# A transformer layer with eight experts: adding expert rows into the output by scatter, instead of result tables and a closing pass

## What was changed

`ydram` and the closing pass are dropped. In the attention stage SyncE stores the rows of `xall` of each sequence to `out` as soon as they are final, and loads the sequence's `gb` into the payload `pl`, so that a queue row holds 128 features, weight, token number and the 128 values of `gb` (258 values in place of 130). In the block loop VectorE multiplies by weight and `gb` in one operation, and GpSimd's scatter adds its rows to `out` (`compute_op=ALU.add`). A token stands in two experts' queues, so an adding scatter waits until the one two blocks before has landed, and, where its block is the first of an expert or a dummy, until the one just before has landed; the counts for that wait are computed in the table and read into GpSimd's registers, eight at a time. The work buffers of the block loop now lie in `pt`. `out` gets 128 rows more for padding, which are cut off afterwards.

```diff
-PAYW = D + 2
+PAYW = 2 * D + 2
...
-        ysb = sb("ysb", [P, XBUF, D])
+        flat = pt[:, :, :, :].rearrange("p a b c -> p (a b c)")
+        xTs = flat[:, 0:2 * P].rearrange("p (n c) -> p n c", n=2)
...
+        ysb = flat[:, 2 * P + 4 * HW:2 * P + 4 * HW + XBUF * D].rearrange("p (n c) -> p n c", n=XBUF)
...
         @block.sync
...
+            def rows_out(u):
+
+                need(sp, s["base_ready"], num(u) + 1)
+                sp.dma_start(out_rows[:, col(u, T), :],
+                             xall[:, xtile(u)].rearrange("p (t d) -> p t d", d=D)).then_inc(s["rows_out"], DMA)
+                need(sp, scat[par(u)], half(u) * (DMA * 4))
+                row = modrow[col(u), 4 * D:5 * D].rearrange("(o b) d -> o b d", o=1)
+                sp.dma_start(pl[:, par(u), :, :, D + 2:].rearrange("p t k d -> p (t k) d"),
+                             row.to_broadcast([P, 2 * T, D])).then_inc(gb_in[par(u)], DMA)
...
                     stack(qdram, stq, stq_in, "q_out", 0, f)
+                if norm:
+                    rows_out(u)
...
-            yv = ydram.rearrange("(k n p) d -> p k n d", p=P, k=2)
-            ov = out.rearrange("b (t p) d -> p (b t) d", p=P)
-            for n in range(NCH):
-                for k in range(2):
-                    sp.dma_start(ybuf[k][:, n * TCH * D:(n + 1) * TCH * D].rearrange("p (t d) -> p t d", d=D),
-                                 yv[:, k, n * TCH:(n + 1) * TCH, :]).then_inc(s[f"yin{n}"], DMA)
-            for n in range(NCH):
-                sp.wait_ge(s["sum3"], n + 1)
-                sp.dma_start(ov[:, n * TCH:(n + 1) * TCH, :],
-                             xall[:, n * TCH * D:(n + 1) * TCH * D].rearrange("p (t d) -> p t d", d=D))\
-                  .then_inc(s["out_done"], DMA)
...
         @block.vector
...
                 if route:
                     need(dve, s["c0_ready"], num(q) + 1)
+                    need(dve, gb_in[par(q)], (half(q) + 1) * DMA)
                     tt(pl[:, par(q), :, 1, D], ex[:, par(q), :], pl[:, par(q), :, 0, D], ALU.mult)
...
+            chain(tt(bh[:, 0, :], bf_[:, 0, :], ge[:, :, NE1], ALU.add))
+            cp(bh[:, 1, 0:1], ge[:, 0:1, NE1])
+            chain(tt(bh[:, 1, 1:NBLK], bh[:, 0, 1:NBLK], bh[:, 0, 0:NBLK - 1], ALU.is_gt))
+            chain(tt(bh[:, 1, :], bh[:, 1, :], ge[:, :, NE1], ALU.max))
+            chain(stt(out=bh[:, 2, :], in0=bh[:, 1, :], scalar=float(DMA), in1=cst[0:1, C_USE:C_USE + NBLK],
+                      op0=ALU.mult, op1=ALU.add))
+            ts(bi[:, 2, :], bh[:, 2, :], float(DMA), None, ALU.max)
...
                     need(dve, yscat[slot(b)], uses(b) * DMA)
-                    ts(ysb[:, slot(b), :], YP[b[1] % 2][:, 0:D], xb[:, slot(b), D:D + 1], None, ALU.mult)\
+                    stt(out=ysb[:, slot(b), :], in0=YP[b[1] % 2][:, 0:D], scalar=xb[:, slot(b), D:D + 1],
+                        in1=xb[:, slot(b), D + 2:2 * D + 2], op0=ALU.mult, op1=ALU.mult)\
                         .then_inc(s["y_ready"], 1)
...
-            dve.wait_ge(s["gba_in"], DMA)
-            bch = TCH // T
-            for n in range(NCH):
-                dve.wait_ge(s[f"yin{n}"], 2 * DMA)
...
         @block.gpsimd
...
+            pool.wait_ge(s["rows_out"], (B + 1) * DMA)
...
+            def landed(k, count):
+
+                at = slice(nb_(k), nb_(k) + count) if isinstance(k[0], int) else bass.ds(k[0] * UNR2, count)
+                apart(pool)
+                _, counts = nc.values_load_multi_w_load_instructions(
+                    bi[0:1, 2, at], engines=[mybir.EngineType.Pool], min_val=DMA, max_val=DMA * (NBLK // XBUF + 1))
+                return counts
+
+            def add_rows(b, before):
+
                 need(pool, s["y_ready"], nb_(b) + 1)
-
+                if not isinstance(b[0], int) or nb_(b) >= 2:
+                    need(pool, yscat[slot(plus(b, -2))], (uses(plus(b, -2)) + 1) * DMA)
+                if not isinstance(b[0], int) or nb_(b) >= 1:
+                    pool.wait_ge(yscat[slot(plus(b, -1))], before)
                 pool.reg_add(bound, below, 1)
-                G.indirect_dma_start(ydram, bass.IndirectOffsetOnAxis(xb[:, slot(b), D + 1:D + 2].bitcast(u32), 0),
-                                     ysb[:, slot(b), :], None, bounds_check=bound, oob_is_err=False)\
+                G.indirect_dma_start(out, bass.IndirectOffsetOnAxis(xb[:, slot(b), D + 1:D + 2].bitcast(u32), 0),
+                                     ysb[:, slot(b), :], None, bounds_check=bound, compute_op=ALU.add)\
                  .then_inc(yscat[slot(b)], DMA)
...
+            for n, before in enumerate(landed((0, 0), UNR2)):
+                add_rows((0, n), before)
+            with pool.Fori(1, M1) as m:
+                for n, before in enumerate(landed((m, 0), UNR2)):
+                    add_rows((m, n), before)
+            for n, before in enumerate(landed((M1, 0), NBLK - M1 * UNR2)):
+                add_rows((0, M1 * UNR2 + n), before)
...
-            c[:, C_ID0 + 2 * t + k] = k * NTOK + t * P + p
+            c[:, C_ID0 + 2 * t + k] = t * P + p
...
+    c[:, C_USE:C_USE + NBLK] = np.maximum(np.arange(NBLK) - 1, 0) // XBUF * 16
+    c[:, C_PAD + D + 1] = (NTOK + p).astype(np.int32).view(np.float32)
```

More of the change, by code:

```diff
@@ L58 @@
 VW = 32
+XBUF = 8
 QBLK = NTOK // P + 1
@@ L63 @@
 NBLK = (2 * NTOK) // P + E - 1
-PAYW = D + 2
-PADID = 1 << 20
+PAYW = 2 * D + 2
 C_ID, C_UT, C_ONE, C_MASK, C_TRIG, C_SIGN = 0, 128, 256, 384, 512, 1024
@@ L72 @@
 C_BLK = C_ID0 + 4
-C_PAD = C_BLK + NBLK
+C_USE = C_BLK + NBLK
+C_PAD = C_USE + NBLK
 CW = C_PAD + PAYW
@@ L85, in adaln_kernel @@
     queue = nc.dram_tensor("queue", [(DUMMY + 1) * P, PAYW], fp32).ap()
-    ydram = nc.dram_tensor("ydram", [2 * NTOK, D], fp32).ap()
     qdram = nc.dram_tensor("qdram", [2, 3, QR, NG * S], bf16).ap()
@@ L252, in adaln_kernel @@
         NE1 = E - 1
-        XBUF = 8
         UNR2 = XBUF
@@ L265, in adaln_kernel @@
         bf_ = sb("bf_", [1, 3, NBLK])
-        bi = sb("bi", [1, 2, NBLK], i32)
+        bi = sb("bi", [1, 3, NBLK], i32)
+        bh = sb("bh", [1, 3, NBLK])
         xb = sb("xb", [P, XBUF, PAYW])
-        xTs = sb("xTs", [P, 2, P])
-        sg = sb("sg", [P, 2, HW])
-        hidT = sb("hidT", [P, 2, HW])
         wgu = sb("wgu", [P, 2, 2, HW])
-        ysb = sb("ysb", [P, XBUF, D])
[L274 to L278, removed]
+        flat = pt[:, :, :, :].rearrange("p a b c -> p (a b c)")
+        xTs = flat[:, 0:2 * P].rearrange("p (n c) -> p n c", n=2)
+        sg, hidT = (flat[:, 2 * P + 2 * HW * n:2 * P + 2 * HW * (n + 1)].rearrange("p (n c) -> p n c", n=2)
+                    for n in range(2))
+        ysb = flat[:, 2 * P + 4 * HW:2 * P + 4 * HW + XBUF * D].rearrange("p (n c) -> p n c", n=XBUF)
         GUB, XP, YP = SCB, (OB, FA), (FB, BK)
-        names2 = """table_step table_ready pad_ready padded z_wgu wgu_ready gba_in xt_done xts_ready gu_done
-            sg_ready hid_ready y_done y_ready yin0 yin1 yin2 yin3 yin4 yin5 yin6 yin7
-            sum1 sum2 sum3 out_done""".split()
+        names2 = """table_step table_ready pad_ready padded z_wgu wgu_ready xt_done xts_ready gu_done
+            sg_ready hid_ready y_done y_ready
+            rows_out gb_in0 gb_in1""".split()
         s.update({n: sem(n) for n in names2})
+        gb_in = [s["gb_in0"], s["gb_in1"]]
         xb_in = [sem(f"xb_in{n}") for n in range(XBUF)]
@@ L356, in _ @@
             sp.dma_start(queue[DUMMY * P:(DUMMY + 1) * P, :], cst[:, C_PAD:C_PAD + PAYW]).then_inc(s["dummy_out"], DMA)
+            out_rows = out.rearrange("(n p) d -> p n d", p=P)
+            sp.dma_start(out_rows[:, NT, :], cst[:, C_PAD:C_PAD + D]).then_inc(s["rows_out"], DMA)
             sp.wait_ge(s["modrow_out"], DMA)
@@ L427, in _ @@
             load((0, 0), UNR2, queues_written)
-            sp.wait_ge(s["pv_done"], 4 * B)
-            gb_rows = modrow[:, 4 * D:5 * D].rearrange("(o b) d -> o b d", o=1)
-            sp.dma_start(gba[:, :, :], gb_rows.to_broadcast([P, B, D])).then_inc(s["gba_in"], DMA)
             with sp.Fori(1, M1) as m:
@@ L435, in _ @@
                 sp.wait_ge(yscat[n], (NBLK - n + XBUF - 1) // XBUF * DMA)
-            yv = ydram.rearrange("(k n p) d -> p k n d", p=P, k=2)
-            ov = out.rearrange("b (t p) d -> p (b t) d", p=P)
-            for n in range(NCH):
-                for k in range(2):
-                    sp.dma_start(ybuf[k][:, n * TCH * D:(n + 1) * TCH * D].rearrange("p (t d) -> p t d", d=D),
-                                 yv[:, k, n * TCH:(n + 1) * TCH, :]).then_inc(s[f"yin{n}"], DMA)
-            for n in range(NCH):
-                sp.wait_ge(s["sum3"], n + 1)
-                sp.dma_start(ov[:, n * TCH:(n + 1) * TCH, :],
-                             xall[:, n * TCH * D:(n + 1) * TCH * D].rearrange("p (t d) -> p t d", d=D))\
-                  .then_inc(s["out_done"], DMA)
-            sp.wait_ge(s["out_done"], NCH * DMA)
         @block.tensor
@@ L1168, in _ @@
             G = nc.gpsimd
[L1169 to L1175, removed]
```

(16 more changed lines are left out.)

## The computation

```python
h = layernorm(x) * (1 + ca) + sa
x = x + ga * attention(h)                # 16 heads, causal, latent projections
h = layernorm(x) * (1 + cb) + sb
# ffn(h) = h + alpha * sum over the token's 2 best of 8 experts e:
#          combine[e] * (silu(n @ gate[e]) * (n @ up[e])) @ down[e],  n = rmsnorm(h)
out = x + gb * ffn(h)                    # gb: one vector of 128 for each sequence
```

## The kernel as it stood

| | |
|---|---|
| median of three runs | 551.09 us |
| the profiled execution's own time | 551.89 us |
| its span in the profile | 550.0 us |
| busy: TensorE matmul / VectorE / ScalarE / GpSimd | 74% / 67% / 55% / 53% |
| DMA | 62.38 MB, 52163 packets, mean 113 GB/s |
| scatter into `ydram`, L1179 | 71 times, 69.4 us busy, 978 ns each |
| scatter into `queue`, L1159 | 64 times, 73.2 us busy, 1144 ns each |

### One profiled run, no edit

How to read it: one execution, slowest core, us unless ns; L and a number is a source line. 1 busy time by engine, 2 the same in 40 slices (tenths; PEclk the granted TensorE clock), 3 DMA queues, 4 the chain that set the end, 5 groups by cost and what they waited for, 6 DMA issues and landing times.

```text
span 550.0 us, 12641 instructions
## 1 busy us (share of the span) xinstructions
PE 407.2 (74%) x3643; PEld 325.9 (59%) x3644; DVE 366.5 (67%) x1235; ACT 301.6 (55%) x579; POOL 289.6 (53%) x324
## 2 busy tenths in 40 slices
PE   3369987977787687778776762099999999999400
PEld 1236655655565465556544442089999999999400
DVE  4536999869996786899876857235544454555284
ACT  2237777746874675678746632245655655565100
POOL 4431364647765765776657657314444444444453
PEclk9967999879998998999989965589999999999855
DMA  8166655426643742565446281332221222212194
GB/s 275 28 153 109 150 128 150 117 75 147 158 116 84 145 118 71 146 166 125 119 117 129 58 333 61 90 105 64 58 68 46 63 59 64 54 53 63 42 292 139
DMA packets 52163, 62.38 MB, mean 113 GB/s; under 512 B 7167, under 2 KB 45056, under 8 KB 49568
## 3 DMA queue, kind: packets, MB, share of 16 engines
q1 hardware_dynamic: 47808, 53.48, 38.4%
q0 software_dynamic: 4320, 8.47, 5.2%
HBM read 41.29 MB, written 21.09 MB: 113 GB/s over the span
## 4 chain that ended last, share of the span: by engine, by line
PE 28%; POOL 10%; issue 7%; DVE 5%; DMA 3%; SPq 3%; ACT 1%; POOLq 0%; DVEq 0%; ACTq 0%
PE SC L630 17%; POOL queue L1159 4%; PE FB L644 4%; PE BK L644 4%; DVE stq L1085 2%; SPq L411 1%; DMA ydram<-ysb,xb 1%; POOL rstd L1127 1%; DMA stk<-ydram 1%; POOL gbh L1130 1%; PE OB L637 1%; DVE stq L1081 1%; POOL rstd L1152 1%; DVE pt L863 1%; DMA xb<-queue 1%
## 5 line engine op out<-in xcount | busy, mean ns | idle before, releaser
L1179 POOL DMA_INDIRECT ydram<-ysb,xb x71 | 69.4, 978 | 98.9 <-DVE ysb L1071 97.5
L630 PE MATMUL SC<-xTs,wgu 128*128 128x128 f32 x852 | 110.1, 280 | 1.9 <-DVE xTs L1060 1.0
L662 ACT ACTIVATE pt<-SC 128x768 f32<-128x768 f32 x128 | 101.4, 809 | 15.1 <-PE SC L470 14.9
L630 PEld LDWEIGHTS SC<-xTs,wgu 128*128 128x128 f32 x852 | 102.7, 195 | 3.7 <-issue 3.6
L863 DVE SCALAR_TENSOR_TENSOR pt<-pt,mask 128x512 f32<-128x512 f32 x128 | 90.0, 703 | 6.1 <-ACT pt L662 4.9
L1159 POOL DMA_INDIRECT queue<-pl,dest x64 | 73.2, 1144 | 17.6 <-issue 17.6
L778 ACT ACTIVATE wgu<-gu,ws 128x704 f32 x71 | 62.1, 875 | 20.4 <-issue 20.3
L785 ACT ACTIVATE sg<-SC 128x384 f32<-128x384 f32 x71 | 34.8, 490 | 59.2 <-PE SC L630 58.6
L493 PE MATMUL OB<-pt,va 128*32 128x256 f32 (+1 forms) x1024 | 57.2, 342 | 11.7 <-DVE pt L865 9.5
L1065 DVE TENSOR_TENSOR hidT<-sg,SC 128x384 f32<-128x384 f32 x71 | 39.3, 554 | 31.5 <-PE FB L644 16.4
L469 PE MATMUL SC<-stq,stk 96*128 96x256 bf16 x256 | 56.0, 285 | 4.0 <-DMA stq<-qdram 2.9
(11 more groups left out here) (166 smaller groups left out, 865.0 us busy)
## 6 DMA issues: line engine op xcount, KB each, us to landing
stk<-kdram SPq DMA_DIRECT2D x96, 96.0 KB
stq<-qdram SPq DMA_DIRECT2D x96, 96.0 KB
xb<-queue SPq DMA_DIRECT2D x71, 65.0 KB, 1.9
kdram<-ks SPq DMA_DIRECT2D x16, 288.0 KB, 2.7
qdram<-qs SPq DMA_DIRECT2D x16, 288.0 KB
bc<-modrow SPq DMA_DIRECT2D x16, 256.0 KB, 5.0
gu<-gup SPq DMA_DIRECT2D x1, 2816.0 KB, 11.9
xall<-x SPq DMA_DIRECT2D x4, 512.0 KB, 9.4
```

The costliest lines, as they stand in the source:

```text
L630: last = mm(GUB[b[1] % 2][:, n, c * P:(c + 1) * P], wgu[:, b[1] % 2, n, c * P:(c + 1) * P], xTs[:, b[1] % 2, :], start=True, stop=True)
L662: af(pt[:, p, :, 0:S + P], SCB[p % 2][:, :, 0:S + P], ACT.Exp, scale=SC)\
L1179: G.indirect_dma_start(ydram, bass.IndirectOffsetOnAxis(xb[:, slot(b), D + 1:D + 2].bitcast(u32), 0), ysb[:, slot(b), :], None, bounds_che ...
```

## Forecast, written ahead of the run

The prediction took TensorE to bound the kernel until its last expert block, then a pass that only moves results. It summed 551.1 - 30.2 + 4 (gate) + 3 (attention) + 8 (single file) = 536 us, range 523 to 562.

## Measured

The kernel now needs 6.3% more time.

| | before | after |
|---|---|---|
| median of ten runs | 550.81 us | 588.26 us |
| profiled execution: its own time, its span | 551.89, 550.0 us | 586.41, 584.6 us |
| DMA | 62.38 MB, 52163 packets | 71.40 MB, 59348 packets |

The change makes the kernel slower: ratio 1.0627, 95% interval 1.0569 to 1.0685. (Ratios here leave disturbed runs out, so they are not quite quotients of the medians.)

A forecast was written before the change was run, and what follows sets the result against it.

The forecast's parts named there:

- The closing pass disappears, 30.2 us less: After the last scatter into the table: everything from 519.75 us of the 550.0 us span is removed, 30.2 us.
- The gate load delays the table by 4 us: Before the block table: the last batch's gate lands about 346, so the table and everything behind it start 4 us later.
- Attention grows by 3 us from 10 MB more: Attention stage: it moves about 10 MB more, for which 3 us were allowed.
- An adding scatter takes 3.2 us to land: Block loop: adding also reads the rows, so 3.2 us, between 2.1 and 4.0, against 2.09 for a plain scatter.
- Eight blocks then need 16 us, a narrow fit under 17, and the single-file blocks add 8 us in all: Block loop: about 13 us with two in flight plus 3.1 for register reads; expert changes and idle end blocks add 8.
- The other side: Block loop: scatter takes 4.0 us, eight blocks 17.4, single-file blocks 2.7 more each; GpSimd bounds, about 562 us; slower: 0.18.

## Afterwards

### Why the prediction was wrong

The main cause of the slowdown is the order between the adding scatters. Each must wait for one in flight, and with that wait GpSimd can no longer send them at the pace at which TensorE finishes blocks. With that order taken out of blocks 0 to 63, the second choices added to rows of their own (so that the output lacks them) and adding, reads and loads kept, the kernel took 549.8 us, 0.9987 of the kernel before (0.9947 to 1.0027), where the change as made takes 588.3, 1.0627 of it; the stretch from block 0 to block 64 fell from 182.75 to 148.67 us, and was 139.15 before. The order is dear because an adding scatter lands late: with every wait kept and a plain scatter in its place the stretch took 151.37 us.

Point by point, with what the forecast of 536 us said:

- *The closing pass disappears, 30.2 us less.* Right, slightly over-sized: from the start of the last block's scatter to the end it took 32.3 us before and 6.6 after, 25.8 less. The last adding scatter and what follows its issue stay.
- *The gate load delays the table by 4 us.* Right mechanism, half the size. The stretch between attention and the first scatter grew by 8.1 us, and fell by 6.8 when the last two gates were loaded early, in buffers of their own. The forecast took the duration of another broadcast of 256 KB, 5.0 us; the gates, written in pieces of 512 bytes where that one has 2 KB, took 9.7 (that the pieces are the reason was not tried). It also missed that the load of the batch before waits as well: VectorE stood 6.9 us for one gate and 2.5 us for the next. The first of these loads was issued 9.6 us late, because a scatter out of the same payload buffer had not landed.
- *Attention grows by 3 us from 10 MB more.* Not decided: it ended 0.7 us later in the two traces, but between 332 and 343 us in other runs that changed little or nothing of that stage.
- *An adding scatter takes 3.2 us to land.* Right in single file, 3.23 us in the chain, and in part luck: 3.2 was picked between 2.1 and 4.0 and not worked out. With two in flight and no reads, most landings in the chain took 3.4 to 3.9 us.
- *Eight blocks then need 16 us, a narrow fit under 17, and the single-file blocks add 8 us in all.* This step failed: the loop lost 51.6 us (43.6 to block 64 and 8.0 behind it), and eight blocks in a quiet round took 19.96. It took the landing time for the whole cycle. But 0.9 us pass between a landing and the next scatter's start, so one in flight (single file) gives 4.1 us a block, and two in flight gave 2.30 without reads and without single file, 18 us for eight and not 13. GpSimd's own issue, 1.55 us a scatter for the plain one's 0.98, was left out of the sum: without order up to block 64, issue and reads alone came to 17.75 us for eight blocks. The reads, taken as 3.1 us that fit in, cost 10.9 us over 64 blocks: at a read the starts are up to 4.9 us apart, longer than a landing, so nothing is in flight for a while. And the count of single-file blocks was too low: a floor under the counts makes each of blocks 1 to 8 wait for the scatter before it, though the first nine blocks are all of one expert; the diff shows this and the forecast did not see it. The single-file blocks, put at 8 us, cost 24.4 up to block 64 alone. Letting blocks 1 to 7 go shortened the stretch by 13.9 us and took the kernel from 1.0627 to 1.0388 of the kernel before (1.0251 to 1.0525).
- *The other side: if the scatter takes 4.0 us, GpSimd becomes the bound, 562 us.* The mechanism came true without its condition; a landing of 3.2 us was enough, and the time of 588 us lies beyond even this side. (Its 17.4 us for eight blocks do not follow from its own terms: 16 us for eight scatters at 4.0, two in flight, and 3.1 for the reads are 19.1.)

The 43.6 us lost up to block 64 divide by the runs like this, in the order in which the waits were taken out (another order would divide them otherwise): 16.6 for the single file of the first nine steps and 7.8 for that at later changes of expert (both by leaving out the wait for the scatter just before), 9.7 for the wait two blocks back (158.33 against 148.67 without any), 9.5 for what is left without order. That last part is not split further by a run; the trace of the kernel without order shows scatters 1.86 us apart and 4.7 us at each read, together 17.75 us for eight blocks.

That the waits are needed at all stands in the Trainium skill, "DMA: Bandwidth & Descriptors", section "Rules for kernel authors": an accumulating DMA reads its destination and writes it later, and another write that lands in between is lost, so the earlier DMA's semaphore is to be waited for. No run here shows a lost addition. The same page of the Trainium skill, section "Anatomy of one DMA", puts a fixed cost of about 2 us on a DMA issued by GpSimd, mostly waiting for the receipt of the write. The plain scatter's 2.1 to 2.3 us to landing agree with that, and the adding one's 3.2 us lie above it.

### What to carry to other kernels

When writes become read-modify-writes, their independence is lost, and a latency that nobody waited for turns into a cycle: cost it as landing, counted from the start of the issue and with as many in flight as there will be, plus the way from the landing to the next start, divided by the number in flight, and compare that with the pace of the loop. Compare the engine's own issue and other work with that pace as well. An order that is needed only at group boundaries should not be paid elsewhere: look at what a clamp or a default does in the first round. And small loads added to a stage with slack can still stand before its last step, where there is none.

### What the runs showed of the hardware

Adding in an indirect scatter of 128 rows of 512 bytes made GpSimd's own time go from 0.97 to 1.55 us, and the median time to landing from 2.2 to 3.4 us (the same kernel with all its waits, without and with adding). Reading eight registers from SBUF kept GpSimd from issuing for about 3 us. A broadcast of 256 KB into pieces of 512 bytes took 9.7 us where one into pieces of 2 KB took 5.4, in the same kernel; the two stand at different places, and the pieces were not tried alone.
